# Merging four DMA transposes into one, and a sigmoid by single PSUM banks, in an attention and gated-FFN block

### What is the reference?

```python
def block(x):                                   # one sequence: [2048, 1024]
    h = ln(x)
    Q, K = poincare(h, z_q, b_q), poincare(h, z_k, b_k)
    V = h @ w_v.T + b_v
    x = x + ln(softmax(Qh @ Kh.T / 8) @ Vh)     # per head, heads joined again
    h = ln(x)
    prev = shift_by_one_token(h)                # zeros for the first token
    xr = mu_r * h + (1 - mu_r) * prev
    xk = mu_k * h + (1 - mu_k) * prev
    r = sigmoid(xr @ W_r.T)
    k = square(relu(xk @ W_k.T))
    return x + ln(r * (k @ W_v.T))
```

### What was edited?

At four places four DMA transposes of 128 x 1,024 become a single one of 128 x 4,096, and the four transposes of the denominators become one over a three-dimensional view. In `emit_head1` and `emit_bndC`, where each of the four waited for its own normalized tile, the single one waits for the last tile. In `emit_ffn1R` the sigmoid is made per column: three passes over 512 elements of one PSUM bank, eight times a block, in place of three over 1,024 of both banks, four times a block; the buffer between the passes is half as wide.

```diff
--- before.py
+++ after.py
@@ -189,7 +189,7 @@
     r_fm = pool.alloc(NCH * QB, BF16)
     of_fm = pool.alloc(NCH * QB, BF16)
     of_tm = pool.view(pool.marks["attn_tm"], 4 * D, BF16)
-    sgE = pool.alloc(2 * QB, F32)
+    sgE = pool.alloc(QB, F32)
     k0b = pool.alloc(QB, BF16)
     x1n_fm = pool.alloc(NCH * QB, BF16, "x1n_fm")
     x1n_tm = pool.alloc(4 * D, BF16)
@@ -431,15 +431,11 @@
                     ALU.mult, ALU.add),
                     waits=[tk_ln, pc.get("xtm_free_%d" % par)], inc=1))
             tS_ln = p.last["s"]
-            tk_xf = []
-            for tt in range(4):
-                tk_xf.append(Y(lambda y, tt=tt, xnf=xnf, xntm=xntm:
-                               y.dma_start_transpose(
-                    r3(xnf[:, tt * D:(tt + 1) * D]),
-                    r3(xntm[:, tt * D:(tt + 1) * D])),
-                    waits=[tk_xn[tt], pc["xnf_free"][par]], inc=16,
-                    sem="y_xp"))
-            tk_xf_all = tk_xf[-1]
+            tk_xf_all = Y(lambda y, xnf=xnf, xntm=xntm:
+                          y.dma_start_transpose(
+                r3(xnf[:, :]), r3(xntm[:, :])),
+                waits=[tk_xn[3], pc["xnf_free"][par]], inc=16,
+                sem="y_xp")
             pc["xtm_free_%d" % par] = tk_xf_all
             return {"xf_all": tk_xf_all, "par": par, "base": base,
                     "xnf": xnf, "tk_xn3": tk_xn[3], "tS_ln": tS_ln}
@@ -773,23 +769,18 @@
                 waits=[("g_rc", p.cnt["g_rc"]), cy.get("rcp")],
                 inc=16, sem="y_dn")
             cy["dn"] = tk_dn
-            tk_xa = []
-            for tt in range(4):
-                tk_xa.append(Y(lambda y, tt=tt, afm=attn_fm2[bnd["qb"] % 2]:
-                               y.dma_start_transpose(
-                    r3(attn_tm[:, tt * D:(tt + 1) * D]),
-                    r3(afm[:, tt * D:(tt + 1) * D])),
-                    waits=[bnd["evac7"], cy["x1stt"], cy["of_free"]],
-                    inc=16, sem="y_xp"))
-            cy["afm_free"][bnd["qb"] % 2] = tk_xa[-1]
-            tk_dt = []
-            for tt in range(4):
-                tk_dt.append(Y(lambda y, tt=tt: y.dma_start_transpose(
-                    den_tm[:, tt * 16:(tt + 1) * 16],
-                    den_sb[0:16, tt * 128:(tt + 1) * 128]),
-                    waits=[tk_dn], inc=16, sem="y_xp"))
-            bnd["xa"] = tk_xa[-1]
-            bnd["dt"] = tk_dt[-1]
+            tk_xa = Y(lambda y, afm=attn_fm2[bnd["qb"] % 2]:
+                      y.dma_start_transpose(
+                r3(attn_tm[:, :]), r3(afm[:, :])),
+                waits=[bnd["evac7"], cy["x1stt"], cy["of_free"]],
+                inc=16, sem="y_xp")
+            cy["afm_free"][bnd["qb"] % 2] = tk_xa
+            tk_dt = Y(lambda y: y.dma_start_transpose(
+                den_tm[:, :].rearrange("p (b t) -> p b t", t=16),
+                den_sb[0:16, :].rearrange("p (b t) -> p b t", t=128)),
+                waits=[tk_dn], inc=16, sem="y_xp")
+            bnd["xa"] = tk_xa
+            bnd["dt"] = tk_dt
 
         def emit_bndA_v(bnd):
             tk_rcp = V(lambda v: v.reciprocal(rc_tm[:], den_tm[:]),
@@ -843,14 +834,11 @@
                     lncol("inv", tt), lncol("nminv", tt),
                     ALU.mult, ALU.add),
                     waits=[tfin3, cy["x1ntm_free"]], inc=1))
-            tk_xnf = []
-            for tt in range(4):
-                tk_xnf.append(Y(lambda y, tt=tt: y.dma_start_transpose(
-                    r3(x1n_fm[:, tt * D:(tt + 1) * D]),
-                    r3(x1n_tm[:, tt * D:(tt + 1) * D])),
-                    waits=[tk_x1n[tt], cy["v2"]], inc=16, sem="y_xp"))
-            cy["x1ntm_free"] = tk_xnf[-1]
-            bnd["xnf_all"] = tk_xnf[-1]
+            tk_xnf = Y(lambda y: y.dma_start_transpose(
+                r3(x1n_fm[:, :]), r3(x1n_tm[:, :])),
+                waits=[tk_x1n[3], cy["v2"]], inc=16, sem="y_xp")
+            cy["x1ntm_free"] = tk_xnf
+            bnd["xnf_all"] = tk_xnf
 
         def emit_bndD(bnd):
             tk_xnf_all = bnd["xnf_all"]
@@ -909,20 +897,16 @@
                         skip_group_check=True),
                         waits=[cy["mix_r"], tk_wset, pu[dc % 2]],
                         inc=(1 if ci == NCH - 1 else 0))
-                if dc % 2 == 0:
-                    continue
-                tk_e = Sc(lambda s: s.activation(
-                    sgE[:], psc[:, 2048:3072], AF.Exp, scale=-1.0),
-                    waits=[tk_rp, tk_sg[dc - 2] if dc >= 2
+                tk_e = Sc(lambda s, dc=dc: s.activation(
+                    sgE[:], p_ff[dc % 2], AF.Exp, scale=-1.0),
+                    waits=[tk_rp, tk_sg[dc - 1] if dc >= 1
                            else cy.get("sgfree")], inc=1)
                 Sc(lambda s: s.activation(sgE[:], sgE[:], AF.Ln,
                                           bias=smcol("cone", 0)), inc=1)
-                tk_sg[dc] = tk_sg[dc - 1] = Sc(
-                    lambda s, dc=dc: s.activation(
-                        r_fm[:, (dc - 1) * QB:(dc + 1) * QB], sgE[:],
-                        AF.Exp, scale=-1.0),
-                    waits=[cy["rfree"]], inc=1)
-                pu[0] = pu[1] = tk_e
+                tk_sg[dc] = Sc(lambda s, dc=dc: s.activation(
+                    r_fm[:, dc * QB:(dc + 1) * QB], sgE[:], AF.Exp,
+                    scale=-1.0), waits=[cy["rfree"]], inc=1)
+                pu[dc % 2] = tk_e
 
         def emit_ffn1K(bnd):
             tk_ka = bnd["ka"] = [None] * NCH
@@ -976,17 +960,14 @@
             bnd["of_last"] = tk_of[-1]
 
         def emit_ffn2(bnd):
-            tk_ot = []
-            for tt in range(4):
-                tk_ot.append(Y(lambda y, tt=tt: y.dma_start_transpose(
-                    r3(of_tm[:, tt * D:(tt + 1) * D]),
-                    r3(of_fm[:, tt * D:(tt + 1) * D])),
-                    waits=[bnd["of_last"], cy["of_free"], cy["x1stt"]],
-                    inc=16, sem="y_xp"))
-            cy["ofx"] = tk_ot[-1]
+            tk_ot = Y(lambda y: y.dma_start_transpose(
+                r3(of_tm[:, :]), r3(of_fm[:, :])),
+                waits=[bnd["of_last"], cy["of_free"], cy["x1stt"]],
+                inc=16, sem="y_xp")
+            cy["ofx"] = tk_ot
             bnd["tV4"] = lnv_red(
                 lambda tt: of_tm[:, tt * D:(tt + 1) * D],
-                [tk_ot[-1]] * 4, alt=True)
+                [tk_ot] * 4, alt=True)
 
         def emit_ffn3(bnd):
             tS4 = lnv_inv(bnd["tV4"], alt=True)
```

### Where does the old version spend its time?

The page is one execution under the profiler, slowest core; times in us unless marked ns, Lnnn a source line. Parts: engine busy times, 40 slices in busy tenths (PEclk is TensorE's granted clock), DMA queues, the critical chain, the costliest instruction groups (busy, mean ns, idle before and its releaser), DMA issues.

```text
span 3297.7 us, 27636 instructions; the slowest of 8 cores (3291.1 to 3297.7 us)
## 1 busy us (share of the span) xinstructions
PE 1813.1 (55%) x7360; PEld 552.6 (17%) x7360; DVE 1452.7 (44%) x2455; ACT 1663.4 (50%) x1625; POOL 162.3 (5%) x256
## 2 busy tenths in 40 slices
PE   0363462267677777771506463425776876867614
PEld 0121120011122121120202121201111211212201
DVE  2255554211544626626425555441126264373464
ACT  0143645577756766651102644655776576566401
POOL 0001011000000000000000011010000000000000
PEclk9995786598899899896857785757888988989857
DMA  5512113522413314302062122063223042241111
GB/s 75 120 52 48 45 36 65 104 71 61 93 44 82 95 30 106 86 21 59 15 138 58 48 61 48 10 109 84 71 59 94 15 122 69 49 126 47 44 34 39
DMA packets 325784, 217.09 MB, mean 66 GB/s; under 512 B 276224, under 2 KB 284544, under 8 KB 325632
## 3 DMA queue, kind: packets, MB, share of 16 engines
q1 hardware_dynamic: 287488, 109.87, 15.1%
q0 software_dynamic: 38144, 105.45, 13.2%
HBM read 169.03 MB, written 42.21 MB: 64 GB/s over the span
## 4 chain that ended last, share of the span: by engine, by line
ACT 30%; PE 26%; DVE 24%; DMA 7%; issue 7%; SPq 4%; DVEq 1%; ACTq 1%; POOL 0%; POOLq 0%
ACT pool L1114 17%; PE psc L904 4%; DVE dump L371 3%; DVE dump L368 3%; PE psc L682 3%; PE psc L645 3%; PE psc L958 3%; PE psc L933 3%; PE p_attA L1058 2%; PE psc L1089 2%; ACT pool L537 2%; ACT pool L540 2%; DMA w_sb<-wvT 2%; PE p_attB L1066 2%; DMA pool<-pool 2%
## 5 line engine op out<-in xcount | busy, mean ns | idle before, releaser
L1114 ACT ACTIVATE pool<-psc 128x1024 bf16<-128x1024 f32 x1024 | 1048.9, 1024 | 508.2 <-PE psc L1096 426.7
L1058 PE MATMUL p_attA<-pool 128*128 128x512 bf16 x1024 | 420.6, 411 | 406.0 <-ACT pool L1114 240.5
L1089 PE MATMUL psc<-pool 64*128 64x512 bf16 x1024 | 416.4, 417 | 46.5 <-DMA pool<-s_vaug 46.5
L1066 PE MATMUL p_attB<-pool 128*128 128x512 bf16 x1024 | 424.8, 415 | 0.0
L1096 PE MATMUL psc<-pool 64*128 64x512 bf16 x1024 | 416.6, 417 | 0.0
L1119 DVE CAST pool<-p_attA 1x512 bf16<-1x512 f32 x64 | 43.8, 685 | 819.2 <-PE p_attB L1066 782.9
L682 PE MATMUL psc<-w_sb,pool 128*128 128x512 bf16 x512 | 142.2, 442 | 288.2 <-DVE pool L697 288.2
L904 PE MATMUL psc<-pool,w_sb 128*128 128x512 bf16 x512 | 119.3, 387 | 218.5 <-DVE pool L889 186.5
L1058 PEld LDWEIGHTS p_attA<-pool 128*128 128x128 bf16 x1024 | 99.5, 97 | 729.2 <-issue 729.2
L461 PE MATMUL psc<-dump,ones_bf 128*128 128x512 bf16 x64 | 33.4, 542 | 284.4 <-DVE dump L455 284.3
L1089 PEld LDWEIGHTS psc<-pool 64*128 64x128 bf16 x1024 | 91.2, 94 | 515.4 <-issue 515.4
(11 more groups left out here) (129 smaller groups left out, 2455.7 us busy)
## 6 DMA issues: line engine op xcount, KB each, us to landing
pool<-s_vaug SPq DMA_DIRECT2D x64, 520.0 KB, 5.5
pool<-s_kfm SPq DMA_DIRECT2D x64, 512.0 KB, 3.4
pool<-x POOLq DMA_DIRECT2D x8, 2048.0 KB, 8.8
pool<-x POOLq DMA_DIRECT2D x32, 512.0 KB, 4.0
out<-pool POOLq DMA_DIRECT2D x32, 512.0 KB, 2.9
s_vaug<-pool POOLq DMA_DIRECT2D x32, 260.0 KB, 2.3
s_qfm<-pool POOLq DMA_DIRECT2D x32, 256.0 KB, 4.6
s_kfm<-pool POOLq DMA_DIRECT2D x32, 256.0 KB, 4.6
```

The lines of the kernel that those rows point to most:

```text
L1058: T(lambda t, c=c, po=po, vof=vof: t.matmul(p_attA[:, :], vsl[:, vof:vof + 128], PT[:, po:po + 512], start=(c == 0), stop=(c == 15), skip_ ...
L1066: tk = T(lambda t, c=c, po=po, vof=vof: t.matmul(p_attB[:, :], vsl[:, vof + 65:vof + 193], PT[:, po + 512:po + 1024], start=(c == 0), stop ...
L1089: T(lambda t, kof=kof, qof=qof, reg=reg: t.matmul(psc[:, reg:reg + 512], Ksl[0:64, kof:kof + 128], Qsl[0:64, qof:qof + QB], start=True, st ...
L1114: lambda s, reg=reg, po=po: s.activation(PT[:, po:po + 1024], psc[:, reg:reg + 1024], AF.Exp, scale=0.125),
```

### What were the times without the change?

| what | before |
|---|---|
| time, median of two runs | 3329.85 us (3302.28 and 3357.43) |
| profiled execution, its own time | 3299.27 us |
| span of its slowest core | 3297.7 us |
| TensorE matmuls busy | 1813.1 us (55%) |
| ScalarE busy | 1663.4 us (50%) |
| VectorE busy | 1452.7 us (44%) |
| chain that ended last, by engine | ACT 30%, PE 26%, DVE 24%, DMA 7%, issue 7%, SPq 4% |
| mean granted TensorE clock, share of full speed | 0.816 |

### Faster or slower?

New time over old: 0.9919, so faster.

| what | before | after |
|---|---|---|
| time, median of all runs | 3307.21 us (16 runs) | 3278.61 us (17 runs) |
| ratio, after to before | | 0.9919, 95% interval 0.9897 to 0.9941 |
| profiled execution | 3299.27 us | 3276.6 us |
| span of its slowest core | 3297.7 us | 3275.1 us |
| ScalarE busy, instructions | 1663.4 us, 1,625 | 1684.8 us, 1,721 |

The kernel became 0.8% faster (0.6 to 1.0%), about 27 us by the ratio, 28.6 us by the medians and 22.7 us between the two profiled executions, although ScalarE got 21 us more work.

What follows compares the result with a forecast made beforehand. The prediction took the sigmoid stage, where TensorE and ScalarE alternate, and the serial stretch behind each sequence's last query block to set the end. From 3,299 us it took 21 (sigmoid) and 15 (transposes): 3,263 us, range 3,215 to 3,325.

Steps and rivals of the forecast that it cites:

- 21 from the sigmoid: Sigmoid stage: single banks remove TensorE's waits, 22.1 us becoming about 19.4, times eight blocks, 21 us.
- 15 from the transposes: Exposed transposes, together with ScalarE's waits on block statistics: merging was put at a gain of 15 us in all.
- the likeliest case (within 2%): Whole kernel: time within 2% of before, chance 0.66; faster by over 2% had 0.24, slower by over 2% 0.10.
- That ScalarE would pace the stage: Sigmoid stage: three passes per column take about 2.2 us, more than the 1.8 us of eight matmuls.
- That one issue would cost 1.2 us whatever its size: Merged transposes: an issue costs 1.2 us at any size, and one large transpose lands in 5 to 7 us.
- the FFN output, for which 1 to 2 us were promised: FFN output's transpose (L981), 8.3 us as four: merging gains 1 to 2 us.
- the attention output with its denominators, for which 5 us were promised: Two transpose groups of bndA, 13.0 us before: merging gains about 5 us.
- That the x1 transposes would gain nothing: Transposes of the normalized x1, now started behind the last normalized tile: no gain.
- The way to a slower kernel: About 10 exposed transposes: blocks moved one after another, four landings of 4.30 us, about 9 us each, so about 3,368 us.

### Why was the prediction right, and where it was not?

**The sum.** The prediction said 3,263 us, 36 us less than the profiled 3,299, of which 21 from the sigmoid and 15 from the transposes. Measured were 3278.61 us beside 3307.21, a ratio of 0.9919 (0.9897 to 0.9941), about 27 us less; between the profiled executions it was 22.7. Direction, range and the likeliest case (within 2%) were right, and the division was not: the sigmoid gave all of it within the uncertainty, and the transposes nothing that can be measured. That the total held although one of its two terms came to nothing is due to the wide range, not to the reckoning of the transposes.

**The main cause.** The gain comes from making the gate's sigmoid column by column from one PSUM bank, so that TensorE fills the other bank meanwhile. The kernel before with this part alone took 3278.44 us beside 3302.89 (ratio 0.9924, 0.9892 to 0.9957), the same as the whole change. TensorE's waits for ScalarE in this stage (`emit_ffn1R`) fell from 32.0 us over the run to 9.1. The tail behind its last matmul took a little back: 4.04 us until the softmax exponentials resume, where it had been 3.66.

**That ScalarE would pace the stage: right.** The prediction reckoned 2.2 us of passes per column against 1.8 us of matmuls, and a stage of 22.1 us shrinking to 19.4. It measured 19.8 us, with a column every 2.23 us; the passes took 597, 722 and 629 ns. The six stages with attention beside them gave 13.8 us (2.3 each, where 2.7 had been reckoned), and the run with this part alone some 25 us in all beside the 21 reckoned for eight; about 4 us of that fall where no gate is computed, and no run explains them. With the middle pass (Ln) left out, columns came every 1.73 us, the pace of TensorE, and the stage took 15.5 us; 3243.7 us for the run beside 3276.6, one execution each. This is also why the removed waits did not give their full size: ScalarE had more instructions, and 21 us more work, so that TensorE still waits 0.34 us before a column and the tail did not shrink. The Trainium skill (Perfetto Trace Analysis, "Optimizing Scalar/DVE Operations") says that where ScalarE isn't saturated but makes other engines wait, breaking up its instructions may let work finish sooner, at a fixed overhead per instruction. The trace agrees on both: halving a 1,147 ns pass left 722 ns, not 574, and the stage was still 2.3 us shorter.

**That one issue would cost 1.2 us whatever its size: wrong.** This is the step that failed, and with it the 15 us put on the transposes. One issue of 128 x 4,096 took 4.9 to 5.0 us, four times the 1.23 us of 128 x 1,024; that of the attention output took mostly 7.0 to 7.3 us, and its four 6.8 together. Only the denominators' issue, of 16 partitions, stayed at 1.15 us when four times as large. So the FFN output, for which 1 to 2 us were promised, gained none (8.50 us from issue to landing where it had been 8.3), and the attention output with its denominators, for which 5 us were promised, gained 2.5 (10.5 us from 13.0), by the denominators' issues alone. The Trainium skill (Perfetto Trace Analysis, "DMA Instruction — HWDGE (DVE, Sync)") says that the profiled length of such an instruction holds the wait for the descriptor generator, the making of the descriptors and a semaphore update, and not the movement of data. An issue that grows with the size would fit the making of descriptors (1.23 us for eight blocks of 128 x 128 and 4.9 for 32 are both 0.15 us a block), but no run here separates these parts.

**That the x1 transposes would gain nothing, with the input's left out of the sum: both lost.** Where each of four transposes had started behind its own normalized tile, the single one starts behind the last. VectorE's wait for them grew from 4.33 to 7.06 us at the end of the second sequence, and from 4.75 to 7.11 at the first input block of the first. With the fours kept, but each made to wait for the last tile, the kernel took 3321.33 us beside 3302.89 (ratio 1.005, 1.0014 to 1.0086), with waits of 7.5 us in these places: the late start is the loss, not the size of the instruction. The Trainium skill (Perfetto Trace Analysis, "DMA Optimizations") says that splitting a transfer may let parts of it start sooner; here merging took that away, at 2.4 to 2.7 us each time it was exposed.

**How the transposes came to nothing.** With only the denominators' four merged into one, the kernel took 3290.11 us beside 3302.89 (ratio 0.9948, 0.9912 to 0.9984). With all transposes merged and the sigmoid left as it was, it took 3304.44 us (ratio 0.9985, 0.9954 to 1.0015). VectorE waited 13.7 us less for the denominators and the attention output, and 6.8 and 4.5 us more for the input and for x1.

**The way to a slower kernel** that the prediction named, a large transpose moving its blocks one after another at four times the landing, did not come: the merged transpose of x1 landed 6.7 to 8.5 us after its issue began and that of the attention output after 6.7 to 12.7, where four landings in a row of 4.30 us would have been 17. (One transpose took far longer, the FFN output of the first sequence's last block with 31.7 us, but it had taken 33.2 us as four.)

**Open.** By the medians the sigmoid alone is 24.5 us faster and the transposes alone 1.5 us slower, together 23 us, as the 22.7 between the profiled executions of the two kernels; but the interval of the transposes reaches from 15 us faster to 5 slower (3302.89 times its ends), so a few us either way are left open. The late start cost 17 us where its waits explain 14.

### What carries over to other kernels?

Where a matmul engine and an activation engine alternate over two banks, hand each bank over by itself, and then compare the passes of one bank with the matmuls that fill the other: the longer one paces the stage, and more instructions count against the saving. Before merging DMA transposes, read how the issue time goes with the size: here only those at the least issue time of 1.15 to 1.2 us were worth merging. And do not merge transfers whose sources become ready one by one while somebody waits for the last.

### What did the runs show of the hardware that had not been expected?

The issue of a DMA transpose between SBUF tiles took at the least 0.15 us per 128 x 128 block, at 8 blocks as at 32 (1.23 and 4.9 us), and none took less than about 1.15 us: the denominators' 16 x 128 and 16 x 512 took 1.2 and 1.15 us. The attention output's took more, 0.21 to 0.23 us a block, as four (6.8 us) and as one (7.0 to 7.3 us); why is not shown.

TensorE's clock fell behind the stage, before and after. TensorE sat idle for 4.40 us before and for 4.78 us after, until the first exponentials behind the stage were done, and its next matmuls took 0.58 to 0.63 us. Without the Ln pass it sat idle for 2.30 us there, and they took 0.38. The first matmul behind the idle time, before and after:

```profile
954.85 0.58 PE L1058 MATMUL p_attA<-pool 128*128 128x512 bf16 x1 [4.40 <-ACT pool L1114]
958.41 0.58 PE L1039 MATMUL p_attA<-pool 128*128 128x512 bf16 x1 [4.78 <-ACT pool L1095]
```

The granted clock from the views of stretches (us, busy us of PE, PEld, DVE, ACT, POOL, clock, DMA share, GB/s), first of the kernel after, where 1.2 of 2.4 GHz was granted for part of the second stretch, so that its mean is 0.69:

```profile
936.00:953.00 17.00, 15.30 (x68) 6.08 (x66) 8.35 (x18) 12.73 (x20) 0.49 (x1) 1.00 0.27 71
953.00:964.00 11.00, 6.22 (x21) 1.06 (x20) 0.00 (x0) 8.54 (x11) 0.00 (x0) 0.69 0.00 0
```

and of the one without the Ln pass, where it stayed at 2.4 GHz:

```profile
937.00:952.00 15.00, 14.79 (x70) 6.47 (x70) 7.80 (x17) 8.90 (x16) 0.49 (x1) 1.00 0.31 78
952.00:963.00 11.00, 7.26 (x34) 1.79 (x32) 0.00 (x0) 9.95 (x11) 0.00 (x0) 1.00 0.00 0
```
